# Two transformer layers on eight cores: VectorE's sequences cut into single steps, fp4 exponent units computed by ScalarE, a whole silu from the third half of the first FFN on, new orders and PSUM banks

**Profile.** The page is one execution under the profiler, slowest core; times in us unless marked ns, Lnnn a source line. Parts: engine busy times, 40 slices in busy tenths (PEclk is TensorE's granted clock), DMA queues, the critical chain, the costliest instruction groups (busy, mean ns, idle before and its releaser), DMA issues.

```text
span 193.5 us, 4295 instructions; the slowest of 8 cores (191.7 to 193.5 us)
## 1 busy us (share of the span) xinstructions
PE 178.8 (92%) x1517; PEld 144.2 (75%) x1517; DVE 158.7 (82%) x349; ACT 104.3 (54%) x199; POOL 95.3 (49%) x136
## 2 busy tenths in 40 slices
PE   5699999999899999988899999997997999999993
PEld 2266796777576678784598899886877989889892
DVE  6898979999899989798989999996644666489773
ACT  3328778798769868653115251243660446563660
POOL 6229697989957799949557674324000004002000
PEclk9999999999999999999999999999999999999999
DMA  5815709826200300740000207400345000600101
GB/s 126 268 40 138 190 6 242 209 70 163 75 4 0 78 1 3 203 122 2 3 2 0 54 14 196 120 4 1 81 114 139 4 1 5 162 0 5 54 0 54
DMA packets 11860, 14.30 MB, mean 74 GB/s; under 512 B 1280, under 2 KB 10688, under 8 KB 11840
## 3 DMA queue, kind: packets, MB, share of 16 engines
q1 hardware_dynamic: 8960, 8.20, 15.4%
q10 hardware_dynamic: 1824, 3.48, 7.4%
q0 software_dynamic: 1056, 2.36, 4.8%
HBM read 7.15 MB, written 0.52 MB: 40 GB/s over the span
## 4 chain that ended last, share of the span: by engine, by line
PE 65%; DVE 19%; issue 5%; POOL 4%; DMA 2%; ACT 2%; SPq 0%; DVEq 0%; ACTq 0%
PE ps L762 6%; PE ps L798 6%; PE ps L996 5%; PE ps L980 5%; PE ps L904 4%; DVE negm L1282 4%; PE ps L951 4%; PE ps L831 4%; PE ps L870 4%; PE ps L879 3%; PE ps L813 3%; PE ps L839 3%; PE ps L834 2%; DMA rows<-qk 2%; PE ps L875 2%
## 5 line engine op out<-in xcount | busy, mean ns | idle before, releaser
L1282 DVE TENSOR_REDUCE negm<-ps 128x4 f32<-128x768 f32 (+4 forms) x40 | 38.9, 1003 | 1.8 <-PE ps L844 0.9
L1087 ACT ACTIVATE work<-ps 128x1024 f32<-128x1024 f32 (+3 forms) x40 | 31.9, 828 | 10.2 <-PE ps L879 7.3
L691 POOL TENSOR_TENSOR ln_rs<-ln_ve,neg_half 128x1 f32<-128x1 f32 x16 | 10.2, 640 | 48.8 <-DVE ln_ve L1188 48.7
L578 POOL TENSOR_TENSOR work<-work,q_scale 128x768 f32<-128x768 f32 (+4 forms) x18 | 17.8, 992 | 17.1 <-DVE work L569 16.5
L762 PE MATMUL ps<-identb 128*128 128x512 bf16 x87 | 23.4, 400 | 2.2 <-POOLq L646 2.2
L1019 ACT ACTIVATE work<-ps 128x256 f32<-128x256 f32 (+3 forms) x38 | 16.4, 436 | 10.2 <-PE ps L904 7.5
L563 POOL TENSOR_TENSOR work<-work,q_inv 128x768 f32<-128x768 f32 (+4 forms) x18 | 17.6, 980 | 0.0
L904 PE MATMUL ps<-work 128*32 128x256 f32 (+3 forms) x352 | 17.4, 321 | 0.0
L762 PEld LDWEIGHTS ps<-identb 128*128 128x128 bf16 x87 | 8.4, 102 | 10.7 <-POOLq L646 2.2
L831 PE MATMUL ps<-rows 127*128 127x128 f32 (+3 forms) x64 | 15.8, 355 | 0.6 <-DVE negm L1282 0.3
L870 PE MATMUL ps<-rows 128*128 128x256 f32 (+1 forms) x96 | 15.9, 296 | 0.1
(11 more groups left out here) (146 smaller groups left out, 501.9 us busy)
## 6 DMA issues: line engine op xcount, KB each, us to landing
rows<-qk SPq DMA_DIRECT2D x48, 128.0 KB, 2.6
w_first<-in_w_gu POOLq DMA_DIRECT2D x1, 1536.0 KB, 9.0
work<-in_w_att ACTq DMA_DIRECT2D x2, 512.0 KB, 6.6
work<-in_w_qkv ACTq DMA_DIRECT2D x2, 384.0 KB, 6.6
work<-in_w_gu SPq DMA_DIRECT2D x2, 384.0 KB, 5.8
w_gu_h<-in_w_dn POOLq DMA_DIRECT2D x1, 768.0 KB, 5.4
work<-in_w_dn ACTq DMA_DIRECT2D x2, 352.0 KB, 3.5
work<-in_x SPq DMA_DIRECT2D x2, 256.0 KB, 4.6
```

The lines of the kernel that those rows point to most:

```text
L578: return eng.tensor_tensor(blocks(dst), blocks(xn), per_block(q_scale[w], xn.shape[-1] // BLK), ALU.mult)
L1087: act.activation(dst, head_columns(s, n, heads)[:, :, skip:n], ACT.Exp, scale=HD ** -0.5)\
L1282: dve.tensor_reduce(dst, src, AX_X, ALU.max, negate=True).then_inc(sems["max_done"], 1)
```

**Starting point.**

| what | value |
|---|---|
| median of 3 runs | 194.63 us (194.52 to 195.23) |
| the profiled execution | 195.27 us, its span 193.5 us |
| spans of the eight cores | 191.7 to 193.5 us |
| TensorE matmul busy | 178.8 us (92%) |
| VectorE busy | 158.7 us (82%) |
| ScalarE busy | 104.3 us (54%) |
| GpSimd busy | 95.3 us (49%) |
| chain that ended last | TensorE 65%, VectorE 19%, issue 5%, GpSimd 4%, DMA 2%, ScalarE 2% |

**Task.**

```python
x = L0_attn_x                                     # (8, 512, 256), one sequence per core
x = x + L0_attn(layernorm(x))                     # 16 heads of 16, causal, affine gamma/beta, no output projection
x = x + L0_ffn(layernorm(x))                      # fp4 quantised: h = silu(gate) * up, inner width 704
x = x + L1_attn(layernorm(x))                     # 16 heads, window of 64 keys, biases, output projection
x = x + L1_ffn(layernorm(x))                      # int8 weights / 127, silu(gate) * up, inner width 768

def fp4_quant_dequant(x):                         # of inputs, weights and hidden values of L0_ffn, blocks of 16
    xb = x.reshape(shape[:-1] + (shape[-1] // BLOCK, BLOCK))
    scale = jnp.max(jnp.abs(xb), axis=-1, keepdims=True) / 6.0
    scale = jnp.maximum(scale, jnp.float32(1e-12))
    xn = xb / scale
    idx = jnp.searchsorted(_MID, jnp.abs(xn))     # midpoints of the grid 0, .5, 1, 1.5, 2, 3, 4, 6
    q = _GRID[idx] * jnp.sign(xn) * scale
    return q.reshape(shape)
```

**Modification.** VectorE's sequences (layernorm moments, the scale of a quantisation, its rounding, the reciprocal ahead of the normalised output) ran as chained instructions in one step; now each instruction is a step of its own in the list, with its own semaphore. The fp4 unit of `xq` and `hq`, masked out of the exponent bits by VectorE, comes from a ScalarE activation (as `wq` had it), into buffers of their own. From the third part of half 1 on (`u.1.2`), the FFN of layer 0 takes silu from ScalarE's Silu function, which leaves out VectorE's step behind tanh; the layer-1 FFN stays as it was, with tanh in half 3 and Silu in half 4. The layernorm output loses its odd-even reordering of columns, `v_pad`'s memset covers half of it, and all five lists and banks are new.

```diff
 
 ORDERS = {
     "PE": """
-warm.10@0 tp.0.0@7 warm.1@0 tp.0.1@4 warm.13@0 qk.0.0@3 qk.0.1@0 warm.15@1 v.0@2 max.0.0.0@3 max.0.0.1@0 tp.1.0@5
-tp.1.1@2 warm.4@6 negmax.0.0@3 wt.0.0@6 wt.0.1@5 max.0.1.0@0 max.0.1.1@1 qk.1.0@4 negmax.0.1@6 max.0.2.0@3 max.0.2.1@0
-exp.0.0.0@6 exp.0.0.1@5 warm.1@2 negmax.0.2@4 max.0.3.0@3 max.0.3.1@6 pv.0.0.0@2 pv.0.0.1 warm.2@0 out.0.0@2
...
-pv.1.1.1 pv.1.1.2 tpF.1.0@3 wt.4.1@6 pv.1.1.3 negmax.1.3@5 u.1.0@0 u.1.1@3 out.1.1@7 exp.1.2.2@1 exp.1.2.3@6
-exp.1.3.0@4 pv.1.2.0@3 pv.1.2.1 pv.1.2.2 pv.1.2.3 tpF.1.1@7 exp.1.3.1@1 exp.1.3.2@5 out.1.2@0 exp.1.3.3@4 wt.5.0@1
-pv.1.3.0@2 pv.1.3.1 pv.1.3.2 pv.1.3.3 u.1.2@5 out.1.3@0 u.1.3@1 hT.1.0@5 wt.5.1@0 warm.15@3 dn.1.0@0 hT.1.1@4
-warm.12@3 tpF.2.0@7 dn.1.1 warm.1@3 u.2.0@1 hT.1.2@7 u.2.1@4 dn.1.2@6 hT.1.3@1 warm.1@3 tp.2.0@3 tpF.2.1@0 dn.1.3
-u.2.2@2 u.2.3@4 tp.2.1@0 warm.1@7 hT.2.0@7 warm.1@1 qk.2.0@1 qk.2.1@4 dn.2.0@0 hT.2.1@3 v.2@7 warm.1@6 dn.2.1
...
-out.3.1@1 tpF.3.0@2 pv.3.2.1@7 pv.3.2.2 pv.3.2.3 exp.3.3.1@3 c.3.0@1 out.3.2@7 c.3.1@2 pv.3.3.1@7 pv.3.3.2 pv.3.3.3
-c.3.2@5 out.3.3@6 c.3.3@2 tpO.3.0@4 tpO.3.1@3 dc.3.0@5 wo.3.0@0 wo.3.1@7 c.3.4@3 c.3.5@7 dc.3.1 dc.3.2 dc.3.3 warm.4@1
-tpF.4.1@6 tpF.4.0@0 dc.3.4 dc.3.5 c.4.0@2 c.4.1@4 c.4.2@7 c.4.3@5 c.4.4@6 dc.4.0@0 c.4.5@3 dc.4.1 dc.4.2 dc.4.3 dc.4.4
...
+warm.32@0 tp.0.0@7 warm.6@0 tp.0.1@6 warm.9@0 qk.0.0@6 qk.0.1@3 v.0@2 tp.1.1@5 warm.3@0 tp.1.0@7 warm.3@0 max.0.0.0@1
+max.0.0.1@6 wt.0.0@0 wt.0.1@4 max.0.1.0@1 max.0.1.1@2 negmax.0.0@0 qk.1.0@4 negmax.0.1@7 max.0.2.0@6 qk.1.1@1
+max.0.2.1@3 exp.0.0.0@6 exp.0.0.1@2 max.0.3.0@5 exp.0.1.0@3 max.0.3.1@6 negmax.0.2@0 exp.0.1.1@5 max.1.0.0@2
+max.1.0.1@0 wt.1.0@4 pv.0.0.0@5 pv.0.0.1 max.1.0.2@6 pv.0.1.0@2 pv.0.1.1 out.0.0@5 negmax.0.3@3 wt.1.1@0 exp.0.2.0@6
...
+max.1.3.2@0 max.1.3.3@6 pv.1.1.0@5 pv.1.1.1 pv.1.1.2 warm.3@3 exp.1.2.0@1 out.1.0@0 tpF.1.0@4 pv.1.1.3 negmax.1.3@3
+exp.1.2.1@6 exp.1.2.2@1 u.1.0@3 u.1.1@5 wt.4.0@7 exp.1.3.0@1 pv.1.2.0@3 pv.1.2.1 tpF.1.1@6 exp.1.2.3@0 out.1.1@7
+exp.1.3.1@4 pv.1.2.2 pv.1.2.3 exp.1.3.2@0 exp.1.3.3@4 wt.4.1@3 pv.1.3.0@5 out.1.2@2 pv.1.3.1 pv.1.3.2 pv.1.3.3
+warm.4@0 wt.5.0@4 out.1.3@3 u.1.2@1 u.1.3@3 wt.5.1@1 hT.1.0@7 warm.10@0 hT.1.1@2 warm.3@0 tpF.2.0@5 dn.1.0@4 warm.2@0
+u.2.0@6 u.2.1@0 hT.1.2@6 dn.1.1 hT.1.3@2 dn.1.2@3 tpF.2.1@6 dn.1.3 u.2.2@1 tp.2.0@4 tp.2.1@3 u.2.3@6 qk.2.0@1 qk.2.1@3
+hT.2.0@0 hT.2.1@6 v.2@7 warm.2@5 dn.2.0@5 dn.2.1 max.2.0.0@2 max.2.0.1@0 hT.2.2@4 max.2.1.0@5 hT.2.3@3 negmax.2.0@2
...
+pv.3.3.2 pv.3.3.3 out.3.2@5 c.3.0@7 out.3.3@3 c.3.1@2 tpO.3.0@5 tpO.3.1@0 c.3.2@6 wo.3.0@3 wo.3.1@5 c.3.3@7 c.3.4@1
+c.3.5@3 tpF.4.0@0 tpF.4.1@5 dc.3.0@4 dc.3.1 dc.3.2 c.4.0@6 c.4.1@0 dc.3.3 c.4.2@7 dc.3.4 c.4.3@1 c.4.4@5 dc.3.5
+dc.4.0@7 c.4.5@0 dc.4.1 dc.4.2 dc.4.3 dc.4.4 dc.4.5
 """,
     "ACT": """
-w0.0 w0.1 tp.0.0 tp.0.1 qk.0.0 qk.0.1 wq.0.2 qpad.1.0 kpad.1.0 v.0 tp.1.0 tp.1.1 negmax.0.0 wt.0.0 wt.0.1 qk.1.0
...
-exp.1.3.1 exp.1.3.2 exp.1.3.3 pv.1.3.3 wt.5.0 u.1.2 u.1.3 wt.5.1 hT.1.0 hT.1.1 tpF.2.0 hT.1.2 u.2.0 u.2.1 hT.1.3
-tp.2.0 tpF.2.1 biases.0 u.2.2 tp.2.1 u.2.3 hT.2.0 qk.2.0 qk.2.1 hT.2.1 hT.2.2 negmax.2.0 hT.2.3 exp.2.0.0 negmax.2.1
...
+kpad.1.1 w0.0 kpad.1.0 w0.1 tp.0.0 tp.0.1 qpad.1.0 qk.0.0 wq.0.4 tpa.1.1 qk.0.1 tpa.1.0 tp.1.0 tp.1.1 v.0 wt.0.0
...
+pv.1.1.3 u.1.0 exp.1.2.2 u.1.1 wq.5.4 wt.4.0 exp.1.3.0 exp.1.2.3 wth.4.0 exp.1.3.1 tpF.1.1 pv.1.2.3 hq.1.0.4 exp.1.3.2
+exp.1.3.3 wt.4.1 pv.1.3.3 hq.1.1.4 wth.4.1 wt.5.0 wth.5.0 u.1.2 u.1.3 wt.5.1 xq.2.0.4 hT.1.0 tpF.2.0 hq.1.2.4 wth.5.1
+hT.1.1 hq.1.3.4 xq.2.1.4 u.2.0 hT.1.2 hT.1.3 biases.0 u.2.1 tpF.2.1 hq.2.0.4 tp.2.0 tp.2.1 u.2.2 hq.2.1.4 u.2.3 qk.2.0
+hT.2.0 hT.2.1 qk.2.1 hq.2.2.4 hq.2.3.4 hT.2.2 hT.2.3 negmax.2.0 negmax.2.1 exp.2.0.0 exp.2.0.1 tp.3.0 negmax.2.2
...
-max.1.3.1 out.0.3 max.1.3.2 lnF.1.0.0 lnF.1.1.0 wq.4.3 lnF.1.0.1 xq.1.0.0 max.1.3.3 xq.1.0.2 lnF.1.1.1 out.1.0
-xq.1.1.0 tpF.1.0 wq.5.0 xq.1.1.2 u.1.0 out.1.1 u.1.1 wq.5.3 hq.1.0.0 hq.1.1.0 tpF.1.1 out.1.2 hq.1.0.2 hq.1.1.2
-out.1.3 u.1.2 lnF.2.0.0 lnF.2.1.0 u.1.3 hq.1.2.0 lnF.2.0.1 lnF.2.1.1 hT.1.0 xq.2.0.0 xq.2.1.0 xq.2.0.2 hT.1.1 hq.1.2.2
-tpF.2.0 hq.1.3.0 dn.1.1 ln.2.0.0 hq.1.3.2 hT.1.2 u.2.0 xq.2.1.2 ln.2.0.1 u.2.1 hT.1.3 tp.2.0 tpF.2.1 hq.2.0.0 dn.1.3
...
+rcp.0.1 max.1.1.0 out.0.1 max.1.1.1 wq.3.0 max.1.1.2 wq.3.1 rcp.0.2 wq.3.2 out.0.2 max.1.1.3 max.1.2.0 rcp.0.3
+max.1.2.1 out.0.3 max.1.2.2 wq.3.5 stF.1.0 wq.3.6 max.1.2.3 stF.1.1 agF.1.0 wz.4 agF.1.1 lnF.1.0.0 wq.4.0 lnF.1.1.0
+lnF.1.0.1 max.1.3.0 xq.1.0.0 wq.4.1 xq.1.0.1 lnF.1.1.1 xq.1.0.2 xq.1.1.0 max.1.3.1 wq.4.2 xq.1.0.5 xq.1.1.1 xq.1.0.6
+max.1.3.2 xq.1.1.2 max.1.3.3 rcp.1.0 wq.4.5 tpF.1.0 wz.5 wq.4.6 wq.5.0 wq.5.1 wq.5.2 xq.1.1.5 u.1.0 xq.1.1.6 out.1.0
+u.1.1 hq.1.0.0 wq.5.5 hq.1.0.1 hq.1.0.2 hq.1.1.0 wq.5.6 hq.1.1.1 hq.1.1.2 hq.1.0.5 tpF.1.1 rcp.1.1 rcp.1.2 out.1.1
+out.1.2 hq.1.0.6 hq.1.1.5 rcp.1.3 out.1.3 stF.2.0 agF.2.0 lnF.2.0.0 stF.2.1 hq.1.1.6 agF.2.1 lnF.2.0.1 xq.2.0.0
+xq.2.0.1 xq.2.0.2 hq.1.2.0 hq.1.3.0 hq.1.2.1 hq.1.2.2 lnF.2.1.0 hq.1.3.1 hq.1.3.2 xq.2.0.5 xq.2.0.6 hT.1.0 lnF.2.1.1
+xq.2.1.0 xq.2.1.1 tpF.2.0 xq.2.1.2 hq.1.2.5 hq.1.2.6 hq.1.3.5 hq.1.3.6 hT.1.1 xq.2.1.5 xq.2.1.6 hT.1.2 dn.1.1 st.2.0
+hT.1.3 hq.2.0.0 ag.2.0 hq.2.0.1 ln.2.0.0 hq.2.0.2 tpF.2.1 dn.1.3 st.2.1 ag.2.1 ln.2.1.0 ln.2.0.1 hq.2.1.0 ln.2.1.1
...
 def whole_silu(step):
 
 
-    return step[1] == FFN[-1]
+    if step[0] == "c":
+        return step[1] == FFN[-1]
+    return (step[1], step[2]) >= (1, 2)
...
-        def quant_scale(link, w, src, floor):
-            n = src.shape[-1] // BLK
-            v = nc.vector
-            pairs = q_inv[w][:, 0:n // 2, 0:2]
-            link(v.tensor_reduce(pairs, block_pairs(src), AX_X, ALU.max, apply_absolute_value=True))
-            link(v.tensor_scalar(q_neg[w][:, 0:n + 2], q_inv[w][:, 0:n // 2 + 1, 0:2], -1.0 / (6.0 * TIE_DOWN),
-                                 -floor / TIE_DOWN, ALU.mult, ALU.min))
-            return v.reciprocal(pairs, q_neg[w][:, 0:n].rearrange("p (a b) -> p a b", b=2))
+        def quant_max(w, src):
+            return nc.vector.tensor_reduce(q_max[w][:, 0:src.shape[-1] // (2 * BLK), :], block_pairs(src), AX_X, ALU.max,
+                                           apply_absolute_value=True)
+
+        def quant_floor(w, n, floor):
+            return nc.vector.tensor_scalar(q_neg[w][:, 0:n + 2], q_max[w][:, 0:n // 2 + 1, :], -1.0 / (6.0 * TIE_DOWN),
+                                           -floor / TIE_DOWN, ALU.mult, ALU.min)
+
+        def quant_inverse(w, n):
+            return nc.vector.reciprocal(q_max[w][:, 0:n // 2, :], q_neg[w][:, 0:n].rearrange("p (a b) -> p a b", b=2))
 
         def quant_divide(eng, w, xn):
             n = xn.shape[-1] // BLK
-            eng.tensor_scalar(q_scale[w][:, 0:n], q_neg[w][:, 0:n], -TIE_DOWN, None, ALU.mult)
+            eng.tensor_scalar(q_neg[w][:, 0:n], q_neg[w][:, 0:n], -TIE_DOWN, None, ALU.mult)
             return eng.tensor_tensor(block_pairs(xn), block_pairs(xn),
-                                     q_inv[w][:, 0:n // 2, 0:2].unsqueeze(3).to_broadcast([P, n // 2, 2, BLK]), ALU.mult)
-
-        def round_by(link, xn, unit_of):
-            v = nc.vector
-            link(v.scalar_tensor_tensor(xn, unit_of, ROUND_C, xn, ALU.max, ALU.add))
-            return v.scalar_tensor_tensor(xn, unit_of, ROUND_C, xn, ALU.max, ALU.subtract)
-
-        def quant_round(link, xn):
-            exp_b = q_exp[:, 0:xn.shape[-1]]
-            link(nc.vector.tensor_scalar(odd_even(exp_b.bitcast(I32)), odd_even(xn.bitcast(I32)), KEEP_BITS, SET_BITS,
-                                         ALU.bitwise_and, ALU.bitwise_or))
-            return round_by(link, xn, exp_b)
+                                     q_max[w][:, 0:n // 2, :].unsqueeze(3).to_broadcast([P, n // 2, 2, BLK]), ALU.mult)
+
+        def quant_sum(xn, unit_of):
+            return nc.vector.scalar_tensor_tensor(xn, unit_of, ROUND_C, xn, ALU.max, ALU.add)
+
+        def quant_rounded(xn, unit_of):
+            return nc.vector.scalar_tensor_tensor(xn, unit_of, ROUND_C, xn, ALU.max, ALU.subtract)
 
         def quant_scaled(eng, w, dst, xn):
-            return eng.tensor_tensor(blocks(dst), blocks(xn), per_block(q_scale[w], xn.shape[-1] // BLK), ALU.mult)
+            return eng.tensor_tensor(blocks(dst), blocks(xn), per_block(q_neg[w], xn.shape[-1] // BLK), ALU.mult)
...
-                    copy(h_part(h_raw, step[2]), ps[:, s + 1, 0:wide]).then_inc(sems["tanh_ready"], 1)
+                    act.wait_ge(*at("hq_ready", ("hq", i - 1, step[2], 7)))
+                    if whole_silu(step):
+                        act.activation(f_tanh[w], ps[:, s, 0:wide], ACT.Silu)
+                        act.activation(h_part(h_raw, step[2]), ps[:, s + 1, 0:wide], ACT.Copy, scale=2.0)\
+                           .then_inc(sems["tanh_ready"], 1)
+                    else:
+                        act.activation(f_tanh[w], ps[:, s, 0:wide], ACT.Tanh, scale=0.5)
+                        copy(h_part(h_raw, step[2]), ps[:, s + 1, 0:wide]).then_inc(sems["tanh_ready"], 1)
```

(150 more changed lines are left out.)

251 lines of the change are left out of this document (117 added, 134 removed).

**Estimate beforehand.** TensorE and VectorE were taken to share the limit over the first 130 us. The terms +1.4 - 4.8 - 1 + 0.6 gave -3.8, so 190.8 us, shaded to 191.3 for new collisions, range 187.5 to 196.

**After the run.** Faster: a run takes 3.4% less time than it did.

The changed kernel took 187.82 us (median, 187.08 to 189.28) beside 194.57 us for the kernel before: a ratio of 0.966, interval 0.959 to 0.972, so 6.7 us faster. The prediction said 191.3 us, from 187.5 to 196: the direction and the range held, but the gain was twice the one forecast (3.4% instead of 1.7%). In some executions the cores of one die run at a lower granted clock; ratios and differences in this document leave these slow executions out, though a median in us can contain them.

What follows compares the result with a forecast made beforehand.

Steps and rivals of the forecast that it cites:

- The late orders: Second attention and around the last layernorm: single steps placed by urgency shorten the waits by about 1 us.
- VectorE's shed work: Mostly 66 to 125 us: masking and six operations behind tanh leave VectorE, 9.6 us, half reaching the end: -4.8 us.
- The opening: Start: 32 fills instead of 10 delay the first projection 3.4 us; 2 us come back by the attention: +1.4.
- The table loads: On ScalarE, which has slack: two more loads at 1.28 us, one half charged, +0.6 us.
- Fewer fills as the cause: Behind half 1's first hidden-value transpose: 24 fewer fills at 0.23 us bring the gain, 5.5 us; no chance given.

**Why the prediction had the direction and missed the size.**

The main cause of the measured 6.7 us is that the new orders and the lighter VectorE work together; neither gives it alone. The lighter VectorE comes from units computed by ScalarE and from a whole silu in six of the eight parts of the first FFN (from the third part of half 1 on, which the title calls the third half). The new instructions under the old orders took 195.4 us (ratio 1.004 to the kernel before), the new orders with the old VectorE work 194.2 us (0.996), both together 187.8 us (0.966). At the median core's end, too, it is 0.7 us lost, 2.5 us won and 8.1 us won. New PSUM banks went with the new orders in every run, so the two are not told apart.

- **The late orders (the step that failed).** The prediction gave the second attention and the last layernorm 1 us for steps placed by urgency. With the old orders put back from the first transposes of half 3 on (125 us), the changed kernel lost 2.4%, 4.7 us, and kept a gain of 2.0 us. For all the other terms the sum had 2.8 us (1.4 lost, 4.8 won, 0.6 lost), so by this count the miss from 191.3 to 187.8 lies in the late orders. The prediction gave no row for its 1 us and spoke only of waits. But from the first transposed hidden values of half 2 to the end the kernel before needs 77.7 us, 74.7 without a projection of 3.0 us that the new order does earlier, and the new orders 70.1 us, or 70.6 us even with the old VectorE work. One such delay stands in the chain: the way from the last transposed attention output over the output projection to the last layernorm took 7.0 us through ScalarE and VectorE, whose list held gate steps of the FFN between the steps that the layernorm waited for. In the changed order it takes 5.5 us, and TensorE has matmuls to do meanwhile, the last of them 24 gate and up matmuls. That is about 1.5 us of the late gain; where the rest arises was not shown step by step.
- **VectorE's shed work.** The prediction let half of 9.6 us reach the end, without a reason for the half (4.8 us, less 0.6 for table loads). The 9.6 us were right: the durations of VectorE's instructions fell by 10.0 us. Under the new orders the work was worth somewhat more than forecast: with tanh and the masked units back the kernel lost 3.1%, 6.0 us; with only the units back 1.4%, 2.7 us, from two executions. From 90 to 112 us TensorE was then busy 16.6 us instead of 20.1, waiting for quantised hidden values. But the prediction treated the term as one that stands by itself, and it doesn't: under the old orders VectorE's waits from 66 to 125 us grew from 2.0 to 8.7 us, 3.8 of them for ScalarE's units, and the time was 195.4 us. A list that runs in order passes on a shorter step only where the next one is ready. Whether another place for ScalarE's steps in the old lists would have kept some of the gain was not tried. The 6.0 and the 4.7 us do not add up to the gain of 6.7 us, since the first part of the new orders loses time with the long steps: with the old VectorE work the first transposed hidden values of half 2 started 4.6 us later than in the kernel before, 1.6 us of it real loss and 3.0 the projection done earlier.
- **The opening.** The prediction said that 32 fills delay the first projection by 3.4 us and that the attention gives 2 us back, +1.4. The delay was 3.9 us in the median of the cores, and the traces lie 1.0 us apart at the last maximum of layer 0: right in its net. That the fills are a cost was not borne out: with the old counts back the kernel took 187.4 us (0.965). Its first maximum started as late, for two reasons. On cores that kept the full clock it still came 2.9 us later than in the kernel before, as other steps now stand ahead of it. And on five cores 13 fills took 4.5 to 5.3 us instead of 2.97; on four of them the granted clock was 0.61 to 0.69 from 9.7 to 14.1 us.
- **The table loads.** Two more at 1.28 us each, as priced; the 0.6 us charged are half of one load, half of both would be 1.3. No run isolates them. The first transposed hidden values of half 1 start at 91.1 us, with the units back on VectorE at 89.3 and with tanh back as well at 88.7. So of 2.3 us on the way there the units on ScalarE are 1.7, and the whole silu with its load is 0.6; that is one profile each and not shown for the loads alone.
- **Fewer fills as the cause** is excluded for the old orders: 24 filling matmuls less behind 88 us left the time at 1.000 of the kernel before.
- **The clock, which the prediction left out.** In the changed kernel the slowest core ended 2.7 us behind the median core (mean of four executions), in the kernel before 1.1, and the slowest core always had a granted clock of 0.991 or less. In its profile that core waited 1.9 us for rows ahead of 31.4 us and then had a clock of 0.80 up to 40 us. This took about 1.6 us of the gain; without it the forecast would have been missed by more. Fills matter here: without 24 of them in the kernel before, 30 of 80 cores had such a clock, with them 4 of 104.

What stays open: how much of the order's gain needs the sequences cut into single steps, for no run had the new orders with the sequences uncut; and what the gain would be if no core lost its clock.

**What to carry to other kernels.**

In kernels with one fixed list per engine, do not add "less work" and "better order" as two terms: ask for each shortened step what stands next in the list and whether it is ready, and expect nothing from the shortening where it isn't. Price an order by the time that the chain spends off the fullest engine, not by the waits listed for that engine, since fills and small dependent matmuls count as busy. Compare the slowest core with the median core, each with its granted clock, before saying what an order earned: fills that shorten no wait may still hold the clock. Look at steps of a later stage that stand, in an engine's list, between the steps of the one that everybody waits for.
